# Turning the split rows of a mixture of experts with transposing transfers, with the first tiles' steps moved

## What was changed

TensorE no longer turns the split rows, and ScalarE no longer copies them. SyncE issues one transposing transfer for each 128-row half, from zsplit straight to zin. The tiles written out with a table of their own are eight instead of four, and rest on four scattered groups instead of three. The rows of tiles 0 and 1 are loaded before the last store of the attention. The last gate's steps on VectorE run beside the hidden part of tile 0, and the remaining tables beside those of tiles 1 to 3; the steps of the weight scales move to the last attention group. The rank matmuls of the last group stand within layer 1 of tile 1. The writes of padding rows are spread over four tiles, and a few matmuls whose results nobody reads stand ahead of the first tile.

```diff
@@ -47,7 +47,7 @@
...
-def staged(eng, n, steps, turn=2, alike=None, second=None, then={}):
+def staged(eng, n, steps, turn=2, alike=None, second=None, then={}, head=4):
...
@@ -105,9 +105,9 @@
     BACK = 3
 
 
-    FIRST = 4
-    assert 2 * GT * P * BACK - E * (TS - 1) > (FIRST - 1) * TS and FIRST == RING
-    LAST_SCALE = NG - 3
+    FIRST, FIRST_GROUPS = 8, 4
+    assert 2 * GT * P * FIRST_GROUPS - E * (TS - 1) > (FIRST - 1) * TS and FIRST % RING == 0
+    LAST_SCALE = NG - 4
     SCATTERS = 16 * 2 * GT
     VW = D + 1
     NHC = HB * VW
...
@@ -399,26 +407,14 @@
             written_out(NG, [(load_x, 0), (store_q, 3)])
 
 
-            def store_x2(i, u):
-                sp.wait_ge(x2_done, 2 * i + u + 1)
-                sp.dma_start(out_v[dyn(2 * i + u)].rearrange("a p n -> p (a n)"),
-                             x2[:, u].rearrange("p j c -> p (j c)")).then_inc(x2_out[u], 16)
-
-            def load2(i, u):
-
-                if not early(2 * i + u, 2):
-                    load_x2(i, u)
-                if not early(2 * i + u, 1):
-                    load_q(i, u)
-
-            written_out(NG, [(load2, 0), (store_x2, 2)])
-
-
-
-            sp.wait_ge(first_tables, 1)
-            for k in range(BACK):
-                sp.wait_ge(scattered[k], SCATTERS)
-            sp.wait_ge(num_psum, GT * NG)
+
+            def first_loads():
+                sp.wait_ge(first_tables, 1)
+                for k in range(BACK):
+                    sp.wait_ge(scattered[k], SCATTERS * len(range(k, FIRST_GROUPS, BACK)))
+                sp.wait_ge(num_psum, GT * NG)
+                for k in range(2):
+                    load_rows(0, k)
 
             def load_rows(i, u):
                 j = RING * i + u
@@ -434,20 +430,68 @@
                 sp.dma_start(rin[:, u, 0:H].rearrange("p h r -> p (h r)"),
                              scratch[dyn(r, H * P)].rearrange("(p h) r -> p (h r)", p=P)).then_inc(rows_in[u], 16)
 
-            def padding():
-
+            def turn_rows(i, u):
+
+                j = RING * i + u
+                sp.wait_ge(zlo, j + 1)
+                sp.sem_inc(sp_go, 1)
+                if early(j, 1):
+
+                    sp.wait_ge(logit_psum, NG - 1)
+                if not early(j, 2):
+                    sp.wait_ge(l1_psum, 4 * (j - 1))
+                sp.sem_inc(sp_go, 1)
+                for h in range(halves(j)):
+                    sp.dma_start(zin[:, u % 2, :, h * P:(h + 1) * P], zsplit[:, u % 2, h],
+                                 transpose=True).then_inc(turned[u % 2], 16)
+
+            def turn_later(i, u):
+                if not early(RING * i + u, 2):
+                    turn_rows(i, u)
+
+            def store_x2(i, u):
+                sp.wait_ge(x2_done, 2 * i + u + 1)
+                if last_group(i, u):
+                    first_loads()
+                sp.dma_start(out_v[dyn(2 * i + u)].rearrange("a p n -> p (a n)"),
+                             x2[:, u].rearrange("p j c -> p (j c)")).then_inc(x2_out[u], 16)
+
+            def load2(i, u):
+
+                if not early(2 * i + u, 2):
+                    load_x2(i, u)
+                if not early(2 * i + u, 1):
+                    load_q(i, u)
+
+            written_out(NG, [(load2, 0), (store_x2, 2)])
+
+
+            for k in range(2):
+                turn_rows(0, k)
+
+            def padding(experts):
                 sp.wait_ge(tab_steps, 1)
-                for e in range(E):
+                for e in experts:
                     r = sp.value_load(pad_row[0:1, e:e + 1], min_val=0, max_val=E * CAP - TS)
                     sp.dma_start(scratch[dyn(r, TS)].rearrange("(p s) r -> p s r", p=P),
                                  pad[:].unsqueeze(1).broadcast_to([P, TS // P, ROW])).then_inc(pads_out, 16)
+
+            def others():
+
                 sp.wait_ge(tables, 1)
                 sp.wait_ge(spare_out, 16)
                 sp.wait_ge(pads_out, 16 * E)
                 for k in range(BACK):
                     sp.wait_ge(scattered[k], SCATTERS * len(range(k, NG, BACK)))
 
-            staged(sp, NT, [(load_rows, 0)], turn=RING, alike=PAIRS, then={FIRST - 1: padding})
+            def last_padding():
+                padding(range(6, E))
+                others()
+
+            staged(sp, NT, [(lambda i, u: None if early(RING * i + u, 2) else load_rows(i, u), 0), (turn_later, 3)],
+                   turn=RING, alike=PAIRS, head=FIRST,
+                   then={4: lambda: padding(range(2)), 5: lambda: padding(range(2, 4)),
+                         6: lambda: padding(range(4, 6)), 7: last_padding})
 
 
         @block.gpsimd
...
@@ -642,7 +686,7 @@
                 H = halves(j)
                 act.wait_ge(rows_in[u], 16 * (i + 1))
                 if not early(j, 2):
-                    act.wait_ge(zin_psum, j - 1)
+                    act.wait_ge(turned[u % 2], turns(i, u) - 16 * halves(j))
                 a.activation(zsplit[:, u % 2, 0:H, 0:C], rin[:, u, 0:H, 0:C].bitcast(F32), ACT.Copy).then_inc(zhi, 1)
 
             def squares2(i, u):
@@ -660,23 +704,13 @@
             def first_split(i, u):
                 if last_group(i, u):
                     split_hi(0, 0)
-
-            def last_gap(i, u):
-                if last_group(i, u):
-                    zin_copy(0, 0)
-                gap(i, u)
-
-            def zin_copy(i, u):
-                j = RING * i + u
-                W = halves(j) * P
-                act.wait_ge(zin_psum, j + 1)
-                if not early(j, 2):
-                    act.wait_ge(l1_psum, 4 * (j - 1))
-                a.activation(zin[:, u % 2, :, 0:W],
-                             ps[:, 6 + u % 2].bitcast(F16).rearrange("p (c n) -> p c n", n=TS)[:, :, 0:W],
-                             ACT.Copy).then_inc(zin_sb, 1)
-
-            written_out(NG, [(roundings2, 1), (z2t_copy, 1), (first_split, 1), (last_gap, 2), (normalise2, 1), (squares2, 1)])
+                    split_hi(0, 1)
+
+            def gap_in_time(i, u):
+                if not last_group(i, u):
+                    gap(i, u)
+
+            written_out(NG, [(roundings2, 1), (z2t_copy, 1), (gap_in_time, 2), (first_split, 1), (normalise2, 1), (squares2, 1)])
 
 
             def hi_part(i, u):
...
@@ -713,19 +750,21 @@
                     a.activation(y[:, u % 2, h], yv[:, h], ACT.Copy,
                                  scale=meta[:, u, h].bitcast(F32)[:, dyn(e)]).then_inc(y_done, 1)
 
-            def not_first(f):
-
-                return lambda i, u: None if early(RING * i + u, 1) else f(i, u)
-
-            def singles():
+            def split_once(i, u):
+
+                if not early(RING * i + u, 2):
+                    split_hi(i, u)
+
+            def singles(tiles):
...
@@ -1080,12 +1119,16 @@
 
                 def beside(k):
 
-                    if attend and g == BACK + 1:
+                    if attend and g == FIRST_GROUPS + 1:
                         first_step(k)
                     if attend and g == LAST_SCALE and k < 5:
                         w_scale(w, NG + 1, k)
+                    if attend and g == NG - 1:
+                        if k == 0:
+                            dve.wait_ge(wscale, NB)
+                        scale_step(k)
                     if not attend:
-                        scale_step(k)
+                        first_hidden(k)
 
 
                 if attend:
@@ -1205,20 +1248,24 @@
                     low_half(NW - 2)
 
             def last_row_numbers():
-                dve.wait_ge(wscale, NB)
+
+                split_lo(0, 1)
+                low_half(NW - 1)
                 slot2(NG // 2, 0, attend=False)
                 tail_table(0)
-                low_half(NW - 1)
-
-            def tables_head():
-                for k in range(1, 21):
-                    tail_table(k)
-
-            def tables_tail():
-                for k in range(21, 28):
-                    tail_table(k)
-                dve.wait_ge(tab_steps, tail_count[0])
-                v.memset(htmp[:], 0.0).then_inc(tables, 1)
+
+            def beside_hidden(j, n):
+
+                if j == 1:
+                    tail_table(2 * n + 1)
+                    tail_table(2 * n + 2)
+                elif j == 2:
+                    tail_table(17 + n)
+                elif j == 3 and n < 3:
+                    tail_table(25 + n)
+                elif j == 3 and n == 3:
+                    dve.wait_ge(tab_steps, tail_count[0])
+                    v.memset(htmp[:], 0.0).then_inc(tables, 1)
 
             def y_part(i, u, h, e):
                 j = RING * i + u
...
+                elif k == 3:
+                    scaled(1)
+                elif k == 5:
+                    lo_part(0)
+                elif k == 7:
+                    scaled(2)
+                elif k == 9:
+                    lo_part(1)
+                elif k == 11:
+                    scaled(3)
+                elif k == 13:
+                    lo_part(2)
+                elif k == 15:
```

(134 more changed lines are left out.)

## The program it belongs to

```python
def attn(x):                                  # x is normalised first
    Q, K = elu(x @ Wq + bq) + 1, elu(x @ Wk + bk) + 1     # per head
    V = (x @ Wv + bv) / L
    Z = 1.0 / (Q . K.sum(rows) + EPS)
    return (Q @ (K.T @ V)) * Z * L

def ffn(x):                                   # x is normalised first
    probs = softmax(x @ gate_w.T)
    scores, idx = top_k(probs, 2)             # scores divided by their sum
    h = relu(x @ w1[e].T + b1[e])             # for each expert e
    y = h @ w2[e].T + b2[e]
    return sum over the two chosen e of scores[e] * y

x = x + attn(layernorm(x))
x = x + ffn(layernorm(x))
```

## The kernel as it stood

| | before |
|---|---|
| median of 3 runs | 626.73 us (626.54 to 627.5) |
| the profiled execution's own time | 625.54 us |
| its span | 623.5 us |
| mean granted TensorE clock | 0.941 |
| TensorE matmul busy | 560.7 us, 90% |
| VectorE busy | 468.2 us, 75% |
| ScalarE busy | 317.9 us, 51% |
| DMA, mean | 112 GB/s |

### One profiled run, no edit

How to read it: one execution, slowest core, us unless ns; L and a number is a source line. 1 busy time by engine, 2 the same in 40 slices (tenths; PEclk the granted TensorE clock), 3 DMA queues, 4 the chain that set the end, 5 groups by cost and what they waited for, 6 DMA issues and landing times.

```text
span 623.5 us, 14969 instructions
## 1 busy us (share of the span) xinstructions
PE 560.7 (90%) x4178; PEld 433.2 (69%) x4179; DVE 468.2 (75%) x1277; ACT 317.9 (51%) x560; POOL 184.1 (30%) x162
## 2 busy tenths in 40 slices
PE   6999999677844878999999999999999999998992
PEld 5777777576743655787777778777777877775771
DVE  6899996899998685767677776867767676776661
ACT  3998998364453233444544444544444454444440
POOL 4000000037787731122231313223131322313221
PEclk9999999767765898999999999999999999999998
DMA  7968713758848624223232322323222232223100
GB/s 307 380 232 302 275 53 138 228 182 289 285 154 277 240 45 90 36 54 53 50 49 44 53 43 49 52 51 51 53 43 43 53 50 35 37 36 43 18 10 1
DMA packets 30885, 69.93 MB, mean 112 GB/s; under 512 B 5248, under 2 KB 17280, under 8 KB 28672
## 3 DMA queue, kind: packets, MB, share of 16 engines
q1 hardware_dynamic: 17552, 52.16, 24.6%
q0 software_dynamic: 13296, 17.32, 15.8%
HBM read 41.26 MB, written 29.11 MB: 113 GB/s over the span
## 4 chain that ended last, share of the span: by engine, by line
PE 75%; DVE 8%; issue 6%; POOL 6%; DMA 3%; ACT 1%; DVEq 0%; SPq 0%; ACTq 0%; POOLq 0%
PE ps L1499 27%; PE ps L1518 19%; PE ps L1520 10%; POOL rows_by_expert L501 5%; PE ps L1347 4%; PE ps L1355 4%; PE ps L1365 4%; PE ps L1532 3%; PE ps L1327 2%; DMA out<-wkv_sb,meta 1%; DVE yv L1233 1%; DVE yv L1230 1%; PE ps L1343 1%; DMA x_ring<-x 1%; DVE w_split L785 0%
## 5 line engine op out<-in xcount | busy, mean ns | idle before, releaser
L1499 PE MATMUL ps<-zin,w_split 128*128 128x256 f16 (+1 forms) x1872 | 201.5, 266 | 3.8 <-issue 2.8
L520 POOL DMA_INDIRECT out<-wkv_sb,meta x71 | 110.6, 1558 | 287.1 <-ACT wkv_sb L713 268.2
L1499 PEld LDWEIGHTS ps<-zin,w_split 128*128 x1872 | 173.6, 99 | 27.9 <-issue 5.6
L1518 PE MATMUL ps<-w_split,hhi 128*128 x568 | 170.9, 379 | 2.6 <-DVE yv L1233 1.3
L692 ACT ACTIVATE hhi<-hx 128x512 f16<-128x512 f32 (+1 forms) x156 | 91.8, 592 | 128.4 <-DVE hx L1245 127.7
L1245 DVE SCALAR_TENSOR_TENSOR hx<-ps,l_scale,b_scaled 128x512 f32<-128x512 f32 (+1 forms) x156 | 105.8, 698 | 19.0 <-issue 9.6
L1520 PE MATMUL ps<-w_split,hlo 128*128 x568 | 113.0, 273 | 0.0
L501 POOL DMA_INDIRECT rows_by_expert<-rows,idx x64 | 66.7, 1041 | 143.7 <-ACT rows L626 124.5
L1252 DVE SCALAR_TENSOR_TENSOR hlo<-hx,hhi 128x512 f16<-128x512 f32 (+1 forms) x156 | 99.7, 639 | 6.5 <-ACT hhi L692 0.2
L1520 PEld LDWEIGHTS ps<-w_split,hlo 128*128 128x128 f16 x568 | 55.6, 98 | 61.0
L713 ACT ACTIVATE wkv_sb<-yv,meta 128x256 f32<-128x256 f32 x71 | 36.1, 508 | 92.7 <-DVE yv L1233 92.7
(11 more groups left out here) (190 smaller groups left out, 626.2 us busy)
## 6 DMA issues: line engine op xcount, KB each, us to landing
w_split<-w SPq DMA_DIRECT2D x14, 1024.0 KB, 8.6
rin<-rows_by_expert SPq DMA_DIRECT2D x32, 272.0 KB, 2.7
x_ring<-x SPq DMA_DIRECT2D x16, 512.0 KB
q_transposed<-qt_ring SPq DMA_DIRECT2D x8, 512.0 KB, 2.9
qt_ring<-q_transposed SPq DMA_DIRECT2D x8, 512.0 KB, 5.5
out<-x SPq DMA_DIRECT2D x8, 512.0 KB, 6.5
rows_by_expert<-pad_rows SPq DMA_DIRECT2D x9, 272.0 KB, 10.4
w_stage<-w SPq DMA_DIRECT2D x2, 1024.0 KB, 7.4
```

What stands on the lines that cost most here:

```text
L520: g.indirect_dma_start(out=out, out_offset=bass.IndirectOffsetOnAxis(ap=meta[:, u, h, E:E + 1], axis=0), in_=y[:, u % 2, h], in_offset=Non ...
L1499: ins = t.matmul(ps[:, k, h * TS:h * TS + W], w, zin[:, u % 2, zz, 0:W], start=(n == 0), stop=(n == 3 * CC - 1))
L1518: t.matmul(ps[:, 4 + h], hhi[u % 2][:, c, h * P:(h + 1) * P], both, start=(c == 0), stop=False)
```

## On the chip

Change in run time: -3.6%.

The changed kernel takes 603.86 us (median of 4 runs, 602.63 to 605.33) against 626.63 us before: a ratio of 0.964, with a 95% interval of 0.9611 to 0.9668, so it is 22.8 us faster. The profiled execution took 605.33 us (span 603.6 us); it is the slowest of its four, so the two traces differ by 19.9 us and the medians by 22.8 us.

The account below looks back on a forecast made before the run. TensorE was taken to bound the expert stage. Terms 13 + 1.5 + 7 - 2 = 19.5 us off 626.7 gave about 607 us, 8 times in 10 between 598 and 640, with a chance of 0.76 for faster.

Parts of the forecast that it names:

- the turns: Expert stage, TensorE: row turns removed, 29 x 0.45 = 13 us for full tiles, 7 x 0.22 = 1.5 us for short ones.
- the start: Start of the expert stage: spreading VectorE's steps beside eight tiles and loading first rows earlier returns about 7 us.
- the room that the transfers have: Steady tiles: transfers may start when layer 1 two tiles before ends, 15.6 us ahead of use, so should stay hidden.
- 2 us for the first transfers: Start of the stage: 2 us lost, as first transposing transfers land later than a TensorE turn and ScalarE copy.
- 9.2 us of waits at the start: TensorE's waits before the change: 4.58 and 1.76 us for zsplit, 2.83 us that the chain calls issue.
- nearly twice the price: SyncE's queue: a tile's two transfers stay hidden even at nearly twice 5.4 us, with 10.4 us per tile.
- the 5.4 of the prediction: Two transfers one behind the other, 5.4 us, priced by the plain 272 KB row load landing in 2.7 us.
- The prediction's way to a slower kernel: Transfers take 13 us, SyncE's queue sets the pace, 32 full tiles lose 2.6 us each: near 690 us; slower 0.20.

## Review

### Why the prediction was right

607 us were forecast with a range of 598 to 640, a sum of 19.5 us; the medians moved by 22.8 us, to 603.86. The sum came out, but not term by term: the turns were sized about right, the start was worth more than its term, and one step, the room that the transfers have, failed.

**The main cause: TensorE was the bound, and the row turns left its path.** A full tile took 10.89 us, of which 0.45 us were eight turns, and takes 10.44 us now. With the turns put back on TensorE in the changed kernel the time rose by 12.2 us, to 616.02 (11.8 us by the two ratios to the kernel before). With the transposing transfers alone in the kernel before it fell by 16.8 us, from 627.55 in that series to 610.77. The prediction had 14.5 us for the turns, 13 for the full tiles and 1.5 for the short ones, less 2 us for the first transfers: 12.5 us net, close to the 12.2 measured with the new start in place. No row stood behind the 2 us, and that they fit is luck: against the turns on TensorE the first layer 1 comes 1.8 us later, tile 3's 5.1 us. Up to tile 8 the transfers earn nothing on balance (287.97 us, and 288.04 with the turns on TensorE), as the 3.6 us of turns saved there are used up by waits; from there on they bring 10.2 of the 19.9 us between the two traces. The other 9.7 us are the new start's.

**The start: 7 us back was too little.** The new start with the turns still on TensorE earns 11.5 us (616.02 against 627.55), 9.6 us in the trace, all of it up to tile 8. The prediction counted 9.2 us of waits at the start and hoped for 7 of them. It left the clock out: in the kernel before the granted clock was 0.58 from 200 to 210 us and 0.83 from 240 to 250, and layer 1 of tiles 0 and 3 took 7.02 and 7.08 us instead of 5.40; with the new start and the turns on TensorE the clock was 1.00 from 200 to 540 us and the same two took 5.54 and 5.42. That is 3.1 of the 9.6 us.

The earlier first layer 1 (199.84 against 204.98 us into the span) was put down to moving steps on VectorE and to earlier loads. But with the transfers alone it starts at 200.96 already. In the kernel before TensorE's program has tile 1's turn, whose split came behind the gate, ahead of tile 0's layer 1, which began only at 204.98 us although tile 0's turned rows had been copied by 198.06; without the turns it starts 1.21 us after TensorE is free, when its own transfers have landed. Measured against the transfers alone, the changed kernel is 6.9 us faster (603.86 against 610.77). With the transfers alone tile 3's transfers stand behind eight padding writes that take 10.51 us to issue, and its layer 1 starts at 238.92 us; with eight tiles in the first table and the padding spread over four of them, it starts at 234.40. That chain is read from the two traces; spreading the padding was not tried by itself.

**The gate beside the first tile is worth nothing by itself.** With the last gate ahead of tile 0's hidden part again the kernel took 602.56 us, as much as the changed kernel (ratios to the kernel before 0.96 with an interval of 0.9581 to 0.962, and 0.964 with 0.9611 to 0.9668). Its first layer 1 starts 4.8 us later, but the row numbers, and so the padding writes and the transfers behind them on SyncE, come sooner, and TensorE does not wait for tile 2's. In the changed kernel that wait is 3.83 us, the granted clock falls to 0.66 on average from 220 to 230 us, and tile 2's layer 1 takes 8.19 us instead of 5.40; by tile 3 the early start is used up.

**The two parts overlap.** The transfers alone earn 16.8 us and the new start with the turns still on TensorE 11.5 us, 28.3 us together, but both at once 22.8. The traces show the overlap at the start: at tile 8 the transfers alone are 4.5 us ahead of the kernel before, the new start alone 9.6, and both 9.7. Both bring the first layer 1 forward (to 200.96 and 198.04 us), which can be had once, and TensorE waits 12.1 us in all for transfers in the changed kernel, 9.7 of them in the first ten tiles. What the few matmuls ahead of the first tile are worth was not tried.

**The step that failed: the room that the transfers have.** The prediction said that a tile's transfers may start when layer 1 of the tile two before it ends, 15.6 us ahead of their use, and stay hidden at nearly twice the price. They were hidden, but hardly: they start when the rows are split, and ScalarE splits a tile only after it has weighed an earlier tile's result (the split of one steady tile begins at 407.13 us, when that ends). In the steady stretch the issue comes 5.9 us ahead of the layer 1 that reads them. A median landing of 3.4 us behind a first issue of 1.26 us makes 4.7 us, under the 5.4 of the prediction, and about 1.2 us are left. With every tile's transfers done twice in succession, 8.9 us from the first issue to a layer 1 that waited for them, and so less than twice the prediction's 5.4, the kernel took 677.02 us in its one run, 73 us more. The prediction's way to a slower kernel wanted two transfers that take 13 us; by the 5.9 us, as an estimate, tiles wait as soon as the two take longer than that. A window counted from the buffers' release was taken for the window in which the work runs; the input's arrival was the later of the two conditions. At tile 2 it was the place in SyncE's queue: split by 212.57 us, issued at 216.30 behind two padding writes and a row load.

### What to carry to other kernels

Where TensorE is busy all of the time, an instruction that another queue can do in time is worth its full length for each tile: here 0.45 us from tile 11 on, and nothing up to tile 8, where TensorE waited for that queue. Read the length in the steady chain, not in the mean of a group (the page of the kernel before has 224 ns for one turn, eight of which would be 1.8 us). Count a transfer's spare time from the last of its conditions to its use, the arrival of its input and its place in its queue among them, and not from the release of its buffer alone. When steps move between engines, look for what stands behind them on each queue: here the padding writes on SyncE decided at which tile the gain of the start came or went. And look at the granted clock behind each wait: the 3.83 us at tile 2 were followed by a layer 1 that took 2.8 us longer.

### What the runs showed of the hardware

A transposing transfer of 128 x 512 float16 within SBUF holds SyncE's queue for 1.26 us and lands 3.4 us after its issue; a plain row load of more than twice its size holds the queue for 0.35 us and lands after 2.7. The page's queue line gives the price on the engines: before, 52.16 MB took 24.6% of 623.5 us, 153 us of all 16 engines, or 340 GB/s; the change added 9.31 MB and 38,624 packets and brought it to 34.1% of 603.6 us, 206 us, so the transposing part moved at about 9.31 MB / 52.4 us = 178 GB/s, about half the plain rate.

The trace's packets show 512 of 256 bytes and 32 of 4 bytes for each transfer. A transposing packet of 256 bytes took 18 ns at the median, 20.7 on average; the 128 plain packets of 256 bytes in the kernel before took 18 ns as well, and its plain packets of 2176 bytes 88 ns. So the lower rate goes with the small packets, and size for size the transfers are nearly as fast as plain ones. The Trainium skill, page Advanced Engine Details and Errata, section X-Bar Transpose (TRN2), says that transposing transfers are as fast as plain ones and expects 350 to 400 GB/s. Size for size the trace bears out the first; the rate here was 178 GB/s, and the measurement decides.

The DMA engines' busy share in the steady stretch, 250 to 540 us, rose from 0.29 to 0.45, and TensorE waited for a transfer there only at tiles 5 and 9, 0.62 and 0.87 us. The columns of the two fences below are the stretch and its length, busy time of TensorE, its weight loads, VectorE, ScalarE and GpSimd with instructions, the granted clock, the DMA share and GB/s. First the windows view of the kernel before:

```profile
250.00:540.00 290.00, 290.00 (x2341) 220.21 (x2340) 208.65 (x347) 137.78 (x267) 80.95 (x52) 1.00 0.29 48
```

The windows view of the changed kernel:

```profile
250.00:540.00 290.00, 287.98 (x2197) 214.11 (x2195) 217.03 (x359) 117.61 (x249) 85.93 (x56) 1.00 0.45 75
```

TensorE's granted clock is 1.00, the 2.4 GHz level, in both, so the shorter tile of the steady stretch is not a matter of the clock. At the start of the stage the clock differed, as told above: 0.66 from 220 to 230 us in the changed kernel, behind a wait of 3.83 us, and 1.00 with the turns on TensorE, where the longest wait for turned rows was 1.19 us.
